# The order of context products and transposes on TensorE in two 16-head cross attentions

## What was changed

In each step of a long-head round, the context of item n-1 is issued on PE directly behind the scores of item n+2 and ahead of the transposes of item n and the step's key or query tile. It used to be issued behind both. PE's output tiles keep their place at the end of the step. The orders on ACT, DVE and GpSimd, all waits and all buffers are unchanged.

```diff
--- before.py
+++ after.py
@@ -1593,13 +1593,13 @@
                     for n in range(ITEMS + 1):
                         if n + 2 < ITEMS:
                             scores(n + 2)
+                        if n > 0:
+                            context(n - 1)
                         if n < ITEMS:
                             transposes(A, n, first, ps_trans, n)
                         for t in by_item[n]:
                             if tiles[t][0] != "o":
                                 tile(t)
-                        if n > 0:
-                            context(n - 1)
                         for t in by_item[n]:
                             if tiles[t][0] == "o":
                                 tile(t)
```

## The program it belongs to

```python
qh = (q_in @ wq + bq).reshape(b, q_len, H, K)      # b=4, q_len=256, H=16, K=128
kh = (kv_in @ wk + bk).reshape(b, t, H, K)
vh = (kv_in @ wv + bv).reshape(b, t, H, K)
kh = jnp.concatenate([kh, jnp.broadcast_to(bias_k, (b, 1, H, K))], axis=1)   # 257 keys
vh = jnp.concatenate([vh, jnp.broadcast_to(bias_v, (b, 1, H, K))], axis=1)
logits = jnp.einsum('bqhk,bthk->bhqt', qh, kh) / scale
weights = jax.nn.softmax(logits, axis=-1)
ctx = jnp.einsum('bhqt,bthk->bqhk', weights, vh).reshape(b, q_len, H * K)
return ctx @ wo + bo
```

## Where the time went without the edit

| | before |
|---|---|
| time, median of 3 runs (lowest to highest) | 921.62 us (917.72 to 924.7) |
| profiled execution: its own time / its span | 922.72 us / 920.7 us |
| PE busy | 831.6 us, 90% |
| PE weight loads (overlap PE) | 744.5 us, 81% |
| DVE busy | 604.1 us, 66% |
| ACT busy | 533.5 us, 58% |
| GpSimd (POOL) busy | 356.2 us, 39% |
| granted PE clock, mean, as a share of full speed | 0.959 |
| PE's share of the chain of waits that ended last | 68% |
| PE, transposes waiting for DVE's `pt_lo` | 4.7 us in 9 waits |
| PE, contexts waiting for DVE's `cx_lo` | 0.7 us in 2 waits |

### Profiler output for the unedited kernel

The page is one execution under the profiler, slowest core; times in us unless marked ns, Lnnn a source line. Parts: engine busy times, 40 slices in busy tenths (PEclk is TensorE's granted clock), DMA queues, the critical chain, the costliest instruction groups (busy, mean ns, idle before and its releaser), DMA issues.

```text
span 920.7 us, 18486 instructions
## 1 busy us (share of the span) xinstructions
PE 831.6 (90%) x6128; PEld 744.5 (81%) x6128; DVE 604.1 (66%) x1167; ACT 533.5 (58%) x1229; POOL 356.2 (39%) x532
## 2 busy tenths in 40 slices
PE   3688989755799999999999988999999999999798
PEld 3566767555689989989988976998899899898697
DVE  3776656432577677767767776776776777676744
ACT  3555444512377567658648654865775676487331
POOL 3342312523253354344336444533533543443500
PEclk9999989776999999999999999999999999999799
DMA  6420000200010001001013000101100110010000
GB/s 187 158 73 21 1 2 1 70 11 12 1 35 25 24 26 40 14 23 46 11 34 138 12 24 13 47 12 36 34 23 23 33 35 15 20 47 1 1 23 24
DMA packets 17706, 31.71 MB, mean 34 GB/s; under 512 B 2417, under 2 KB 6002, under 8 KB 17138
## 3 DMA queue, kind: packets, MB, share of 16 engines
q1 hardware_dynamic: 17074, 26.77, 9.5%
q10 hardware_dynamic: 576, 4.19, 1.1%
HBM read 29.91 MB, written 1.05 MB: 34 GB/s over the span
## 4 chain that ended last, share of the span: by engine, by line
PE 68%; DVE 4%; ACT 2%; issue 2%; POOL 0%; ACTq 0%; DVEq 0%
PE ps_proj L1213 13%; PE ps_proj L1215 13%; PE ps_proj L1214 13%; PE ps_trans L1241 6%; PE ps_score L1213 4%; PE ps_score L1214 4%; PE ps_score L1215 4%; PE ps_ctx L1213 3%; PE ps_ctx L1214 3%; PE ps_ctx L1215 3%; DVE xn L834 1%; DVE pt_lo L1170 1%; PE ps_score L1231 1%; ACT probs L585 1%; ACT xn L574 0%
## 5 line engine op out<-in xcount | busy, mean ns | idle before, releaser
L432 POOL TENSOR_SCALAR probs<-probs,rden 128x256 f32<-128x256 f32 x256 | 119.5, 479 | 223.7 <-DVE rden L855 223.1
L585 ACT ACTIVATE probs<-ps_score,nmax 128x257 f32<-128x257 f32 x256 | 118.1, 471 | 0.0
L403 POOL TENSOR_TENSOR w_lo<-w_raw,w_hi 128x512 fp32r<-128x512 f32 x72 | 92.5, 1288 | 64.9 <-ACT w_hi L564 64.9
L779 ACT ACTIVATE pt_hi<-ps_trans 128x512 fp32r<-128x512 f32 x128 | 76.9, 601 | 46.3 <-PE ps_trans L1241 45.6
L1170 DVE TENSOR_TENSOR pt_lo<-ps_trans,pt_hi 128x512 fp32r<-128x512 f32 x128 | 87.7, 685 | 19.7 <-ACT pt_hi L779 19.6
L849 DVE TENSOR_REDUCE nmax<-ps_score 128x2 f32<-128x514 f32 x128 | 86.9, 679 | 0.1
L1213 PE MATMUL ps_proj<-ht_hi,w_lo 128*128 128x512 f32 (+1 forms) x192 | 80.2, 418 | 6.0 <-issue 3.7
L1241 PE MATMUL ps_trans<-ident,probs 128*128 128x128 f32 x512 | 77.2, 273 | 4.9 <-DVE pt_lo L1170 4.7
L1213 PE MATMUL ps_ctx<-pt_hi,v_lo 128*128 128x256 f32 x256 | 74.4, 291 | 0.7 <-DVE cx_lo L1131 0.7
L1215 PE MATMUL ps_proj<-ht_hi,w_hi 128*128 128x512 f32 (+1 forms) x192 | 73.4, 382 | 0.0
L1214 PE MATMUL ps_proj<-ht_lo,w_hi 128*128 128x512 f32 (+1 forms) x192 | 73.2, 381 | 0.0
(11 more groups left out here) (159 smaller groups left out, 2540.0 us busy)
## 6 DMA issues: line engine op xcount, KB each, us to landing
w_raw<-in_weights SPq DMA_DIRECT2D x86, 256.0 KB, 2.7
vrow<-in_vrows ACTq DMA_DIRECT2D x2, 1024.0 KB, 5.1
x_sb<-in_x SPq DMA_DIRECT2D x4, 256.0 KB, 4.8
ct_raw<-in_ctxt SPq DMA_DIRECT2D x4, 256.0 KB, 4.1
vtmp<-in_vrows ACTq DMA_DIRECT2D x1, 1024.0 KB, 6.6
xn<-in_vrows ACTq DMA_DIRECT2D x1, 1024.0 KB, 7.9
out<-x_sb SPq DMA_DIRECT2D x2, 512.0 KB, 2.9
rows<-in_rows SPq DMA_DIRECT2D x1, 640.0 KB, 6.3
```

The costliest lines, as they stand in the source:

```text
L403: nc.gpsimd.tensor_tensor(w_lo[:, c:c + UNIT], w_raw[:, u % RING, :], w_hi[:, c:c + UNIT].bitcast(f32), ALU.subtract).then_inc(w_lo_ready, 1)
L432: last = nc.gpsimd.tensor_scalar(e, e, rden[:, n % LIVE, c:c + 1], 1.0, ALU.mult, ALU.mult)
L585: last = nc.scalar.activation(probs[:, n % LIVE, c, 0:width], score_banks(n, width)[:, c, :], ACT.Exp, bias=nmax[:, n % LIVE, c:c + 1], ac ...
L779: nc.scalar.activation(pt_hi[:, n % 2, :], ps_trans[:, :], ACT.Copy).then_inc(A.pt_hi, 1)
```

## Measured

Slower: a run takes 16.0% more time than it did.

| | before | after |
|---|---|---|
| time, median (lowest to highest) | 920.43 us (916.68 to 924.7, 6 runs) | 1067.41 us (1062.99 to 1070.36, 6 runs) |
| ratio, with 95% interval | | 1.1597 (1.1554 to 1.1641) |
| span of the profiled execution | 920.7 us | 1065.7 us |
| PE busy | 831.6 us, 90% | 859.3 us, 81% |
| DVE busy / ACT busy | 604.1 / 533.5 us | 604.8 / 531.6 us |

The change costs 147 us. The work is the same; what is new is that PE stands.

The account below looks back on a forecast made before the run. PE was taken to bound the long-head rounds, with the early context standing on cx_lo: 9 x 1.5 + 7 x 0.6 = 17.7 us per round, 142 us in 8 rounds, 1063 us. Predicted 1060 us, 1020 to 1100 in 8 cases of 10.

Parts of the forecast that it names:

- That PE was full: In the long-head rounds PE was taken as the limit, 99.70 of 100 us busy at full clock, with no PE work added or removed.
- The size of the loop: Context, transposes, tile, tile's hi part, cx_hi, cx_lo, next context: about 3.97 + 0.1 + 0.72 = 4.8 us a step instead of 3.26.
- The count: Stands per long-head round: 9 x 1.5 + 7 x 0.6 = 17.7 us, 142 us in 8 rounds.
- The nine steps: Per ordinary long-head round, nine full stalls of PE before the context, 1.5 us each, release included.
- The other seven: Seven remaining steps per round, put at 0.6 us each; those without key tile or scores were to stand 0.6 to 2.3 us.
- the steps with an output tile beside the key or query tile: Steps of a long-head round that also have an output tile were to hide all but some 0.2 us of the stand.
- The strongest rival: Early context on PE stands on its own item's pt_lo; raised with the follow-up runs, given no chance in the prediction.
- The way to the other side: ACT idles 0.51 us before the tile's hi part; cx_lo might come early, about 922 us; within 1% had chance 0.03.

## Afterwards

### Why the prediction was right, and where it was off

**The cause.** Each product leaves its PSUM bank in two readings, the `_hi` part by ACT and then the `_lo` part by DVE: `cx_hi` and `cx_lo` for the context, which has a single bank. In the kernel before, the context of an item is asked for about 5.1 us after the transposes of the step in which its bank's former content is emptied, and the emptying ends 3.97 us after them. With the change PE asks for it at about 2.54 us, while ACT and DVE still empty the bank last in their step, behind the hi and lo parts of a key or query tile that PE now makes after the context of that step. So the transposes, the tile, its hi part, `cx_hi` and `cx_lo` lie one behind the other between two contexts, with only the next scores on PE beside them, and PE stands until `cx_lo` is done: 122.7 us in 98 waits, against 0.7 us in 2. The measured time went from 920.4 to 1067.4 us. With a second context bank, in a kernel that leaves out the learned key and is otherwise as after the change, the loss is almost gone (933.7 us, against 1070.7 us for the same reduced kernel with one bank). With the orders on ACT and DVE turned, so that the context's parts come ahead of the tile's, the changed kernel takes 949.3 us.

**That PE was full, so that every stand would show in the time: right.** Before, PE was busy 99.70 of 100 us in the attention rounds, after it 84.42. Over the whole kernel PE's recorded idle time grew by 117.3 us, its busy time by 27.7, and the span by their sum, 145.0 us.

**The size of the loop: right, slightly low.** The prediction had a step of 4.8 us, made of 3.97 us from the transposes to the end of `cx_lo`, 0.1 of release and 0.72 of context. The trace has 3.99, 0.15 and 0.78: 4.92 us. When the context was put behind the transposes but left ahead of the tile, the transposes left the loop and the step fell by 0.43 us to 4.49 (1011.9 us in all); when the bank was released by ACT's read alone, the 0.81 us of DVE left it and such steps lasted about 4.1 us (986.6 us in all).

**The count: right in the sum, not in each part.** The prediction had 17.7 us a round of 16 items, 142 us in 8. From the first context of the first round to that of the second the trace has 356.75 - 262.88 = 93.87 us, and 341.00 - 265.64 = 75.36 before: 18.5 us. The nine steps that have a key or query tile and no output tile were to lose 1.5 us each, 13.5 together. From transposes to transposes they lost 1.6 to 1.9 us each, 15.7 together: six lasted 4.9 us and three 5.1 (3.0 to 3.3 before); where the 0.2 us more of these three come from was not traced. The other seven were put at 0.6 us each, 4.2 together, and lost 2.8. So two terms were off in opposite directions, and that the sum came so near is partly luck. Within the seven, the steps with an output tile beside the key or query tile were to lose 0.2 us each; two lost 0.4 (4.70 to 5.11 us), one 0.2, and the one near the end of the round, which has no scores, 1.1. In the first two the stand is the 0.2 us of the forecast, and the slower start of PE after it is the rest.

**The strongest rival, that the context stands on the transposed probabilities of its own item, was not priced in the prediction.** Its hi and lo parts are `pt_hi` (ACT) and `pt_lo` (DVE). In the kernel before, in the step whose transposes began at 503.05, the timeline has:

```profile
504.86 0.68 DVE L1170 TENSOR_TENSOR pt_lo<-ps_trans,pt_hi 128x512 fp32r<-128x512 f32 x1
```

It ended 505.54 - 503.05 = 2.49 us after them, and the early context was due at 2.54: 0.05 us to spare, so the order alone could not dismiss this rival. After the change `pt_lo` ends 2.01 us after its transposes. With the bank released by ACT's read alone, contexts stood on `pt_lo` for 5.2 us in 6 waits, and with two banks for 10.3 us in 13. It is a small remainder, not the cause.

**The way to the other side that the prediction named, that ACT's idle time would let it reach `cx_hi` earlier, didn't happen.** In a step of the kernel after the context's last matmul starts at 457.35, but `cx_hi` at 460.18: ACT had idled for 0.83 us in between, in front of the tile's hi part. The Trainium skill says (PSUM — Partial Sum Buffer, "Engine vs sequencer instructions") that the queues of ScalarE and VectorE are strictly first in, first out; this trace agrees, with those 0.83 us of idling while the context was ready. When the program's order on ACT and DVE was turned, so that the context's parts come ahead of the tile's, 118 us came back.

**What was not tried.** A context fills 256 of the 512 columns of its tile `ps_ctx`, so its other half looks like the second buffer. TensorE would then write a bank while ACT or DVE read it, with nothing to keep them apart. The Trainium skill (PSUM — Partial Sum Buffer, "PSUM bank collisions raise a hardware error") says that such accesses collide even when they touch different columns; no run here shows it, and the split was not run. In the kernel that took 933.7 us the second buffer was a bank of its own.

### What to carry to other kernels

Moving work forward on a full engine is not free because the work is ready: ask which buffer it writes, and where in the *other* engines' orders that buffer is emptied. Write the loop down (this work, what follows it up to the release, the release) and add its durations; if the sum is longer than the step, the engine stands for the difference in every step. The order in which PE fills single buffers and the order in which ACT and DVE empty them should be the same; where they can't be, that buffer needs a second copy. In this kernel either remedy only took back the loss: the early context took 949.3 us with the orders matched and 933.7 with a second bank, against 921 to 922 for the kernel before measured beside them. No form of the move that was run is faster than the kernel before, in which PE was already full.

### What the runs showed of the hardware

**A stand costs more than its idle time.** The record counts 1.44 us of idle time before the context, but the step is 4.92 - 3.26 = 1.66 us longer. Matmuls overlap in the pipeline (0.28 us long, 0.12 us apart); in a stand the last one drains, and the first one after it takes 0.35 us and holds the next back to 0.19 us. So in this step the stand costs 0.22 us more than the wait's line says. The same shows in PE's sums over the whole kernel: its idle time grew by 117.3 us (122.7, less the 0.7 and 4.7 us of waits that stood before), and its busy time by 27.7 us with no instruction added; together they are the 145.0 us that the span grew. By an estimate from the one step, 98 x 0.22 = 21.6 of the 27.7 us are such slow ends and starts, and some 4 us are the lower clock of the next paragraph; the rest is open.

**Now and then a longer stand was followed by a lower clock.** Near the end of the second round, after, the context stood for 2.15 us, and near the end of the first, in the same step, as long. Windows of the kernel after, the first two from the first round, the others from the second (length, then busy us of PE, PE's weight loads, DVE, ACT and POOL, granted clock, DMA share, GB/s):

```profile
324.00:327.00 3.00, 0.89 (x7) 0.92 (x8) 1.31 (x3) 2.48 (x7) 0.15 (x2) 1.00 0.30 87
327.00:330.00 3.00, 3.00 (x22) 2.73 (x21) 0.76 (x2) 1.50 (x3) 2.18 (x3) 1.00 0.02 5
...
418.00:421.00 3.00, 0.98 (x8) 1.01 (x9) 1.31 (x3) 2.48 (x7) 0.15 (x2) 1.00 0.26 87
421.00:424.00 3.00, 3.00 (x11) 2.42 (x10) 0.69 (x1) 0.60 (x1) 2.08 (x3) 0.54 0.00 0
424.00:427.00 3.00, 2.46 (x18) 2.29 (x17) 1.73 (x3) 1.05 (x2) 0.00 (x0) 0.89 0.29 87
```

In the second round PE had worked for 0.98 of 3 us, and in the 3 us behind them its granted clock was 0.54 of full, nearly all of it at the lower of its two levels, 1.2 instead of 2.4 GHz. In the first round it had worked for 0.89 of 3 us, and the clock stayed at 1.00. So the stand alone does not decide it, and what does stays open. The step from one context to the next lasted 426.32 - 420.02 = 6.30 us with the drop and 331.22 - 326.11 = 5.11 without. It came in three of the six rounds that have this stand (6.30, 6.45 and 6.74 us for the step), some 4 us of the 147, and the mean clock of the span hardly moved (0.958 against 0.959).
